# A round's score mask from two 64 by 128 products instead of four 64 by 64 products

**Trace summary.** One profiled execution on the slowest core, in us unless ns is written; L12 is line 12 of the kernel. 1 busy time (PEld: TensorE's weight loads), 2 busy tenths in 40 slices (PEclk: granted clock), 3 DMA queues, 4 the chain that ended last, 5 costly groups with the idle time before them and its releaser, 6 DMA issues. The chain is left out here.

```text
span 1479.3 us, 46474 instructions
## 1 busy us (share of the span) xinstructions
PE 1269.7 (86%) x18157; PEld 913.3 (62%) x18157; DVE 929.2 (63%) x1999; ACT 832.5 (56%) x1464; POOL 686.9 (46%) x683
## 2 busy tenths in 40 slices
PE   4698988788889888887887751999999999999996
PEld 4364555445545544554454430888888888888885
DVE  7256766576567667675676553566666666666764
ACT  1357867567457566665663531555555555555554
POOL 3122424644455347346533475244455445445445
PEclk9799999798688889897997775999999999999998
DMA  5584653645545446436343133556654574564453
GB/s 177 148 237 118 162 137 91 193 101 148 157 119 163 120 124 196 116 95 182 97 129 110 65 131 105 99 72 119 126 115 65 87 160 69 84 106 68 64 70 46
DMA packets 209962, 176.47 MB, mean 119 GB/s; under 512 B 114426, under 2 KB 174458, under 8 KB 209802
## 3 DMA queue, kind: packets, MB, share of 16 engines
q1 hardware_dynamic: 152458, 116.86, 31.0%
q0 software_dynamic: 25728, 34.17, 13.2%
q10 hardware_dynamic: 31616, 23.19, 5.8%
HBM read 66.95 MB, written 89.89 MB: 106 GB/s over the span
## 5 line engine op out<-in xcount | busy, mean ns | idle before, releaser
L1019 DVE TENSOR_REDUCE mx<-p_max 128x4 f32<-128x496 f32 (+1 forms) x248 | 213.2, 860 | 219.0 <-PE p_max L1287 150.0
L829 ACT ACTIVATE probs<-p_exp,unscale 128x736 f32<-128x736 f32 (+1 forms) x256 | 211.1, 825 | 157.1 <-PE p_exp L1287 108.9
L1562 PE MATMUL p_h<-xt_parts,w_hi 128*128 128x256 f16 x1824 | 273.7, 273 | 3.7 <-DVE xt_parts L1650 3.7
L1654 DVE SCALAR_TENSOR_TENSOR t<-p_h,b,t 128x256 f32<-128x256 f32 x272 | 130.8, 483 | 163.0 <-ACT t L1601 154.7
L1699 POOL DMA_INDIRECT out<-yw,tokens x136 | 211.8, 1558 | 28.4 <-POOL tick L1698 18.3
L1698 POOL TENSOR_TENSOR tick<-tick 128x1 f32<-128x1 f32 x136 | 82.7, 608 | 268.6 <-ACT yw L1618 268.6
L1601 ACT ACTIVATE t<-p_h,b,undo 128x256 f32<-128x256 f32 x272 | 148.5, 561 | 88.1 <-PE p_h L1562 79.8
L1562 PEld LDWEIGHTS p_h<-xt_parts,w_hi 128*128 128x128 f16 x1824 | 178.0, 98 | 25.6 <-DVE t L1654 4.8
L1321 PE MATMUL p_out<-probs,v 64*32 64x184 f32 (+1 forms) x4096 | 167.5, 353 | 10.5 <-issue 8.1
L1562 PE MATMUL p_h<-xt_parts,w_lo 128*128 128x256 f16 x912 | 174.0, 273 | 0.0
L687 POOL TENSOR_TENSOR qk_lo<-qf,qk_hi 128x512 f16<-128x512 f32 x64 | 73.8, 1157 | 167.5 <-ACT qk_hi L813 167.5
(11 more groups left out here) (266 smaller groups left out, 2603.5 us busy)
## 6 DMA issues: line engine op xcount, KB each, us to landing
qk_dram<-qk_hi SPq DMA_DIRECT2D x128, 128.0 KB, 2.5
qs<-qk_dram SPq DMA_DIRECT2D x64, 192.0 KB, 4.1
ks<-qk_dram SPq DMA_DIRECT2D x64, 192.0 KB, 4.8
x_in<-in_x SPq DMA_DIRECT2D x64, 128.0 KB, 2.6
qk_dram<-qk_lo SPq DMA_DIRECT2D x64, 128.0 KB, 2.4
w_mat<-in_W ACTq DMA_DIRECT2D x32, 256.0 KB
out<-x_sb SPq DMA_DIRECT2D x64, 128.0 KB
w_split<-w_first_hi SPq DMA_DIRECT2D x24, 256.0 KB
```

Source lines behind the costliest of these rows:

```text
L829: nc.scalar.activation(probs[r % 3][:, :, 0:hi - lo].rearrange("p (e s) w -> p e s w", e=2), p_exp[:, :, 0:2 * WIN].rearrange("p e (s w) - ...
L1019: nc.vector.tensor_reduce(out=maxes, in_=max_buffer(r, p_max, p_exp)[:, :, 0:2 * WIN].rearrange("p e (s w) -> p e s w", s=2)[:, :, :, 0:hi ...
L1562: last = nc.tensor.matmul(p_h[:, m % KC, k, :], w[e][a][:, k, HID * c + P * m:HID * c + P * m + P], xt[:, x, c, :], start=(n == 0 and c == ...
L1654: nc.vector.scalar_tensor_tensor(t3[m // 2][:, m % 2, :], p_h[:, m % KC, 1, :], kept["b13"][:, 1, e, m:m + 1], t1[m][:], ALU.add, ALU.mult ...
```

**Timings so far.**

| | before |
|---|---|
| median of 3 runs | 1489.85 us |
| profiled execution, its own time | 1481.01 us |
| its span | 1479.3 us |
| TensorE matmuls, busy | 1269.7 us (86%), 18157 instructions |
| TensorE weight loads, busy | 913.3 us (62%), 18157 instructions |
| VectorE busy | 929.2 us (63%) |
| ScalarE busy | 832.5 us (56%) |
| GpSimd busy | 686.9 us (46%) |
| granted TensorE clock, mean | 0.901 of full speed |

**Computes.**

```python
q = (x @ Wq + bq).reshape(B, S, H, hd).transpose(0, 2, 1, 3)
...
scores = jnp.einsum('bhqd,bhkd->bhqk', q, k) * inv_sqrt
idx = jnp.arange(S)
band = jnp.abs(idx[:, None] - idx[None, :]) <= half
scores = jnp.where(band[None, None], scores, -1e+30)
attn = jax.nn.softmax(scores, axis=-1)
out = jnp.einsum('bhqk,bhkd->bhqd', attn, v)
```

**Modification.** The bfloat16 identity `ident_bf` is replaced by `twice_bf`, a 128 by 128 matrix in which each 64-row half holds a 64 by 64 identity twice, side by side. In `masked_scores` one product per row half `e` now writes all 128 output partitions, in place of two products that wrote 64 each. The eight score products behind it stay as they are. In the setup, GpSimd fills `twice_bf` with three selections.

```diff
-            for name in ("ident", "ident_bf", "ident_h"):
+            for name in ("ident", "ident_h"):
                 last = nc.gpsimd.affine_select(out=keep[name][:], in_=keep[name][:], compare_op=ALU.not_equal, fill=1.0,
                                                base=0, pattern=[[-1, P]], channel_multiplier=1)
             last.then_inc(s_id, 1)
+            for base in (0, -Q, Q):
+                nc.gpsimd.affine_select(out=keep["twice_bf"][:], in_=keep["twice_bf"][:], compare_op=ALU.not_equal, fill=1.0,
+                                        base=base, pattern=[[-1, P]], channel_multiplier=1)
+                pool.drain()
...
                 for e in range(2):
-                    for half in range(2):
-                        out = scores[Q * half:Q * half + Q, e, 0:2 * WIN].rearrange("p (s w) -> p s w", s=2)[:, :, 0:hi - lo]
-                        nc.tensor.matmul(out, keep["ident_bf"][Q * e:Q * e + Q, Q * e:Q * e + Q],
-                                         keep["mask"][Q * e:Q * e + Q, None, off:off + hi - lo].to_broadcast([Q, 2, hi - lo]), start=True,
-                                         stop=False, tile_position=(Q * e, Q * half), skip_group_check=True)
+                    out = scores[:, e, 0:2 * WIN].rearrange("p (s w) -> p s w", s=2)[:, :, 0:hi - lo]
+                    nc.tensor.matmul(out, keep["twice_bf"][Q * e:Q * e + Q, :],
+                                     keep["mask"][Q * e:Q * e + Q, None, off:off + hi - lo].to_broadcast([Q, 2, hi - lo]), start=True,
+                                     stop=False, tile_position=(Q * e, 0), skip_group_check=True)
                 for s in range(2):
                     for e in range(2):
                         for half in range(2):
                             pr, rows_of = HALF * half + 2 * gk + s, slice(Q * e, Q * e + depth)
                             last = nc.tensor.matmul(scores[Q * half:Q * half + Q, e, WIN * s:WIN * s + hi - lo],
                                                     left[rows_of, pr, Q * k:Q * k + Q], right[rows_of, pr, lo:hi], start=False, stop=True,
                                                     tile_position=(Q * e, Q * half), skip_group_check=True)
```

More of the change, by code:

```diff
@@ L266, in _ @@
         def _(pool):
-            for name in ("ident", "ident_bf", "ident_h"):
+            for name in ("ident", "twice_bf", "ident_h"):
                 nc.gpsimd.memset(keep[name][:], 0.0)
@@ L1445, in build_attention_kept @@
     keep["region_row"] = sb("region_row", [P, NE])
-    keep["ident_bf"] = sb("ident_bf", [P, P], BF16)
+    keep["twice_bf"] = sb("twice_bf", [P, P], BF16)
     keep["mask"] = sb("mask", [P, WIN], BF16)
```

**Estimate beforehand.** TensorE was taken to set the attention's pace (matmuls busy 171.98 of 200 us). 749 shape changes at 0.10 us add 75 us, of which about 55 reach the end: 1545 us predicted, range 1500 to 1580.

**After the run.** The kernel now needs 3.2% more time.

The changed kernel takes 1530.87 us (median of 10 runs, 1523.52 to 1534.08), against 1485.01 us for the kernel before on the same chip: the ratio is 1.0316, with a 95% interval of 1.0280 to 1.0352. The profiled execution took 1528.61 us, its span is 1526.9 us.

What follows compares the result with a forecast made beforehand.

Steps and rivals of the forecast that it cites:

- Little is saved by fewer products: Attention masks: halving mask products from 2048 to 1024 saves at most 0.02 us in each of 512 groups, 10 us.
- A change of shape costs 0.10 us: TensorE in the attention: scores hand over to a same-shape mask after 0.16 us, to 64 by 32 value products after 0.26.
- 749 changes: Wide masks add 512 shape changes between mask and scores, 237 between maxima's scores and following mask: at 0.10 us, 75 us.
- About 55 us reach the end: Of 75 us added on TensorE, part falls into its waits for probabilities and maxima (39.7 and 23.5 us); about 55 remain.
- The other side: Value products' float32 operands, not tile shape, cause the 0.10 us; nothing is added, a few us saved, ending near 1482 us.

**Why the prediction came out as it did.**

The main cause of the loss is shown: the wide masks put changes of tile shape between products that had one shape before, behind each change the next group starts about 0.1 us later, and TensorE sets the pace of the attention (of 47.6 us more span, 45.2 lie in the stretch of the masks, where its matmuls are busy for 75.7 us more). With the four narrow masks kept and only two one-column products of the wide shape added to each group, the kernel took 1562.33 us, 1.0498 of the kernel before; with one-column products of the narrow shape in their place it took 1494.1 us, 1.0070. The loss needs no wide mask, only the wide shape. What fills the 0.1 us, an array that runs empty or weights that load late (behind a change they begin to load when their products start, before they began while the mask ran), the runs do not separate.

- **Little is saved by fewer products: this held.** The prediction read from the starts (0.16 to 0.18 us for four products of 368 columns) that the four already run side by side, and allowed 10 us of gain at most. From two wide masks to the narrow scores it is 0.25 to 0.26 us, and from four narrow masks to an added product of the wide shape 0.28 us; both hold one change of shape, so if a change costs the same both ways, the wide masks gain 0.02 to 0.03 us at most.
- **A change of shape costs 0.10 us: this held.** The prediction took it from the way between scores (64 by 64) and value products (64 by 32), another pair of shapes; that the price is the same was an assumption. Measured at the wide mask it is 0.10 us into the wide shape and about 0.11 out of it, 0.03 of that on the way from the scores to the next group. The Trainium skill's page TensorEngine Tiling (Array Packing), Key Properties, says that a change of tiling mode drains TensorE. The runs agree: with a wide product on one half of the rows, narrow products on the other half waited 0.25 us for it, though the two share no tile.
- **749 changes (512 from a mask to its scores, 237 from the maxima's scores to the next mask), 75 us: this held.** In the stretch of the masks TensorE's busy time rose by 75.7 us. That the sums agree so closely is in part luck: in the round that was read the single ways grew by 0.07 to 0.13 us.
- **About 55 us reach the end: this term was mis-sized; 46 us did.** The profile's stretch grew by 45.2 us, so 30.5 us were taken out of TensorE's idle time in place of the 20 that the prediction let fall away. It named the waits for probabilities and maxima as the place; of the 30.5 us, the waits ahead of the masks gave up 10.5, all of it ahead of the exponentials' (39.7 us fell to 29.0) and none ahead of the maxima's (23.5 and 23.7). Another 9.0 us came from the waits of another job, the transpositions of `x2n`, which ScalarE writes (11.0 to 2.0), and the rest from smaller pauses; each number is of one execution. The predicted 1545 us lie 14 us above the 1530.87 us measured: 9 us by this term, and 5 because the prediction started from 1489.85 us, the median of three runs, where ten give 1485.01.
- **What the prediction did not see: the 749 changes are not alike.** With wide masks for the exponentials alone, 493 of the changes, the time was 1.0213 of the kernel before (1.0133 to 1.0293), about their share by number (1.0208). With wide masks for the maxima alone, the other 256, it was 1.0028 (0.9987 to 1.0070), less than their share (1.0108). Why stays open. In the profiled execution of the second TensorE was 17.1 us busier and 15.7 us less idle, but that execution was the fastest of ten (1480.39 us, median 1490.67), and in all ten the granted clock, 0.906 to 0.917, was at the upper end of what the kernel before had beside it, 0.893 to 0.908, or above; the values' products, which the edit leaves alone, were busy for 162.1 us in place of 167.5.
- **The other side, that the 0.10 us belongs to the float32 operands of the value products, fell.** The added changes lie between bfloat16 and float16 products, and cost as much; products of the same two types in one shape follow each other after 0.16 to 0.18 us in the kernel before.

A lower clock is a small part at most. It fell with the change: over the stretch of the masks 0.86 of full speed was granted before and 0.85 after, over the whole execution 0.901 and 0.893. But the work that the change does not touch took TensorE little longer: the products with the values were busy for 167.5 us before and 167.2 after, the projections of the values for 138.7 and 145.4. No run here shows why the clock falls where changes of shape are added (with one-column products of the wide shape it was 0.871 to 0.880, with those of the narrow shape 0.897 to 0.908).

**What to carry to other kernels.**

Count TensorE's groups by tile shape, not its instructions: in this kernel small products on different tiles run side by side, so merging them into a larger tile saves little, while a shape that differs from its neighbours' costs about 0.1 us on the way in and again on the way out. The price can be read before the change is made, from the starts of neighbouring groups in the timeline, with and without a change of shape. What such a price does to the end has to be measured: of the 75.7 us added on TensorE 45.2 us reached the end, and with wide masks for the maxima alone no loss stood clear of the noise.

**What the runs showed of the hardware.**

A new shape waits also on rows that the product ahead never used; this was seen where one wide mask product preceded two narrow ones on the other row half (0.25 us apart, and side by side when all four were narrow).

The price grows little when the clock is low. Here is a stretch after the change at a granted clock of 0.50, the lower of the two levels (1.2 GHz): its clock, then its matmuls.

```profile
618.10:619.30 1.20, 1.20 (x13) 0.40 (x12) 0.18 (x1) 0.00 (x0) 0.90 (x1) 0.50 0.73 212
```

```profile
618.13 0.49 PE L1283 MATMUL p_max<-mask,twice_bf 64*128 64x368 bf16 x2
618.55 0.52 PE L1290 MATMUL p_max<-ks,qs 48*64 48x184 f16 x8
619.00 0.39 PE L1283 MATMUL p_exp<-mask,twice_bf 64*128 64x248 bf16 x2
```

From mask to scores 0.42 us, where a stretch of the kernel before at the same clock shows 0.30:

```profile
626.60:627.70 1.10, 1.10 (x25) 0.74 (x24) 0.00 (x0) 0.00 (x0) 0.86 (x1) 0.50 0.40 123
```

```profile
627.01 0.52 PE L1280 MATMUL p_exp<-mask,ident_bf 64*64 64x368 bf16 x4
627.31 0.52 PE L1287 MATMUL p_exp<-qs,ks 49*64 49x184 f16 x8
```

So a way out of the wide shape costs 0.12 us at half the clock, against 0.08 to 0.10 at full clock, while the mask's columns themselves take nearly twice as long (0.30 us to the scores, 0.16 at full clock). With the added wide products of one column the same shows: from them to the scores it is 0.11 us at full clock (604.36 to 604.47) and 0.11 us at a granted clock of 0.50:

```profile
418.78 0.18 PE L1289 MATMUL p_exp<-mask,twice_bf 64*128 64x1 bf16 x2
418.89 0.52 PE L1295 MATMUL p_exp<-qs,ks 49*64 49x184 f16 x8
```
